# One-key-set attention of the first layer: another score tile, and sums and division at other places

### Which function is being tuned?

```python
x = x + _L0_attn_ref(_layernorm(x, axis=-1), Wq, Wkv, null_kv, Wout)   # x: 8 x 128 x 128
...
q = (x @ Wq).reshape(b, n, 16, 64).transpose(0, 2, 1, 3) * 64 ** -0.5
kv = x @ Wkv                                                            # 64 columns
kv = concatenate([broadcast_to(null_kv, (b, 1, 64)), kv], axis=1)
sim = einsum('bhid,bjd->bhij', q, kv)
sim = where(causal_mask, -max, sim)
attn = softmax(sim)
out = einsum('bhij,bjd->bhid', attn, kv)
return out.transpose(0, 2, 1, 3).reshape(b, n, 1024) @ Wout
```

### Which lines change?

The stage gets its norm inside, in one block with everything else, and the loop is written out. Score matmuls take one head each, with 64 rows of queries against the 64 rows of the keys, in two row halves and two banks; the null key is column 128 of the keys, so its score is column 128 of the tile. DVE takes the maximum and turns it into a bias; ACT takes the exponential of each head out of PSUM, with this bias and with a sum as second output. DVE inverts the sums, POOL multiplies the weights by them ahead of the turn, and the product with the values has the values as the 64-column weights and gives its result turned already, so the turns of the output and the product behind it are gone. The values have the null row subtracted; the null row's own part of the output is one product added to `x` at the start. The copies of the turned weights go to ACT and DVE by turns. The score tiles have three pairs of banks; projections and the first two units are interleaved.

```diff
-def multi_query_attention(nc, g, w, st):
...
+def multi_query_attention(nc, g, w, st):
+    NH, DH, Q = 16, 64, 4
+    UNITS = B * NH // Q
+    SCALE = DH ** -0.5
+    W = T + 2
+    norm = Norm(nc, g, st)
+    qT, kvT, kv = st.sb("qT", [128, NH // 2, TOK]), st.sb("kvT", [128, B, W]), st.sb("kv", [T, B, DH])
+    causal, null_wide = st.sb("causal", [T, W], BF16), st.sb("null_wide", [128, T])
...
+    bank = g.bank
...
+    def both_banks(s):
+        k = 2 * (s % 3)
+        return g.banks[:, k:k + 2, 0:2 * W].rearrange("p a (j c) -> p a j c", c=W)[:, :, :, 0:T + 1]
...
+        @block.gpsimd
+        def _(pool):
+            norm.set_power(pool)
+            nc.gpsimd.memset(causal[:, T:W], 0.0)
+            nc.gpsimd.tensor_copy(causal[:, 0:T], g.causal_bf[:, 0, :]).then_inc(null_ready, 1)
+            pool.wait_ge(w.loaded, 16)
+            nc.gpsimd.tensor_tensor(kvT[:, :, T], bc(w["null2"][:, 0], 1, B), bc(w["null2"][:, 1], 1, B), ALU.add)
+            nc.gpsimd.tensor_tensor(kvT[:, :, T + 1], bc(w["null2"][:, 0], 1, B), bc(w["null2"][:, 1], 1, B), ALU.add)
+            nc.gpsimd.tensor_tensor(null_wide[:], bc(w["null2"][:, 0], 1, T), bc(w["null2"][:, 1], 1, T),
+                                    ALU.add).then_inc(null_ready, 1)
+            norm.invert(pool, 0)
+            norm.invert(pool, 1)
+            for m in range(UNITS):
+                pool.wait_ge(inverted, m + 1)
+                nc.gpsimd.tensor_tensor(p[:, m % 4, :, 0:T], p[:, m % 4, :, 0:T], bc(inv[:, m % 4, :], 2, T),
+                                        ALU.mult).then_inc(normed, 1)
+        @block.tensor
+        def _(pe):
+            def make(i, lhsT, half):
+                if i >= 4:
+                    await_kept(pe, i - 4)
...
+                last.then_inc(made, 1)
+            def scores(s):
+                n, q, k = s // 4, s % 4, 2 * (s % 3)
+                if s == 0:
+                    pe.wait_ge(null_done, 2)
+                    await_kept(pe, Q0[1])
+                    await_kept(pe, Q0[0])
+                if s == 1:
+                    await_kept(pe, Q0[2])
+                    await_kept(pe, Q0[3])
+                if s == 2:
+                    await_kept(pe, 19)
+                    await_kept(pe, VAL1)
+                if s >= 3:
+                    pe.wait_ge(exped, s - 2)
+                for a in range(2):
+                    nc.tensor.matmul(bank[k + a][:, 0:2 * W], g.ident_bf[:], bc(causal[:], 1, 2), start=True, stop=False,
+                                     skip_group_check=True)
+                for j in range(2):
+                    for a in range(2):
+                        last = nc.tensor.matmul(bank[k + a][:, j * W:(j + 1) * W],
+                                                qT[64 * a:64 * a + 64, 2 * q + j, n * T:(n + 1) * T],
+                                                kvT[64 * a:64 * a + 64, n, :], start=False, stop=True,
+                                                skip_group_check=True)
+                last.then_inc(scored, 1)
+            def turn(m):
+                pe.wait_ge(normed, m + 1)
+                if m >= 1:
+                    await_pT(pe, m - 1)
+                for i in range(Q):
+                    last = nc.tensor.transpose(tps[:, i * T:(i + 1) * T], p[:, m % 4, i, 0:T], g.ident)
+                last.then_inc(turned, 1)
+            def mix(m):
+                await_pT(pe, m)
+                if m >= 1:
+                    pe.wait_ge(oT_kept, m)
+                if m >= 3:
+                    pe.wait_ge(added, (m - 1) // 2)
+                for a in range(2):
+                    last = nc.tensor.matmul(oT_bank[64 * a:64 * a + 64, :], kv[:, m // 4, :],
+                                            pT[:, m % 3, 2 * a * T:2 * (a + 1) * T], start=True, stop=True)
+                last.then_inc(mixed, 1)
+            def project(h):
+                pe.wait_ge(oT_kept, min(2 * h + 3, UNITS))
+                if h >= 1:
+                    pe.wait_ge(added, h)
+                for m in (2 * h, 2 * h + 1):
+                    for j in range(2):
+                        pair = 2 * (m % 4) + j
+                        last = nc.tensor.matmul(out_bank, oT[:, m % 4, j * T:(j + 1) * T],
+                                                w["wout"][:, pair * D:(pair + 1) * D],
+                                                start=(m % 2 == 0 and j == 0), stop=(m % 2 == 1 and j == 1))
+                last.then_inc(projected, 1)
+            pe.wait_ge(w.loaded, 16)
+            pe.wait_ge(null_ready, 2)
+            for j in range(NH // 2):
+                last = nc.tensor.matmul(bank[0][:, 0:D], null_wide[:], w["wout"][:, j * D:(j + 1) * D],
+                                        start=(j == 0), stop=(j == NH // 2 - 1))
+            last.then_inc(null_done, 1)
+            norm.turn(pe, 0, part(0))
+            pe.wait_ge(kept_act, 1)
+            make(KV0, w["wkv2"], 0)
+            make_queries(Q0[0])
+            norm.turn(pe, 1, part(3))
+            make_queries(Q0[1])
+            make_queries(Q0[2])
+            make_queries(Q0[3])
+            make_values(VAL0, 0)
+            scores(0)
+            make_queries(Q0[4])
+            make_queries(Q0[5])
+            make_queries(Q0[6])
+            scores(1)
+            make_queries(Q0[7])
+            make(KV1, w["wkv2"], 1)
+            for i in Q1:
+                make_queries(i)
+            make_values(VAL1, 1)
+            for s in range(2, UNITS + 6):
+                if s % 2 == 1 and 0 <= s - 7:
+                    project((s - 7) // 2)
+                if s < UNITS:
+                    scores(s)
+                if 0 <= s - 4 < UNITS:
+                    mix(s - 4)
+                if s - 2 < UNITS:
+                    turn(s - 2)
+        @block.scalar
...
+            def weigh(s):
+                act.wait_ge(shifted, s + 1)
+                if s >= 4:
+                    act.wait_ge(turned, s - 3)
+                k = 2 * (s % 3)
+                for a in range(2):
+                    for j in range(2):
+                        i = 2 * a + j
+                        last = nc.scalar.activation(p[:, s % 4, i, 0:T + 1], bank[k + a][:, j * W:j * W + T + 1], ACT.Exp,
+                                                    bias=shift[:, s % 4, i:i + 1], scale=SCALE,
+                                                    accum_out=sums[:, s % 4, i:i + 1])
+                last.then_inc(exped, 1)
+            def keep_turned(m):
+                act.wait_ge(turned, m + 1)
+                if m >= 3:
+                    act.wait_ge(mixed, m - 2)
+                nc.scalar.activation(pT[:, m % 3, :], tps[:], ACT.Copy).then_inc(pT_kept_act, 1)
+            norm.square(act, 0)
+            norm.square(act, 1)
+            keep_hT(0)
+            keep_queries(Q0[0])
+            keep_hT(1)
+            keep_queries(Q0[2])
+            keep_queries(Q0[4])
+            weigh(0)
+            keep_queries(Q0[6])
+            keep_queries(Q1[0])
+            weigh(1)
+            keep_queries(Q1[2])
+            keep_queries(Q1[4])
+            keep_queries(Q1[6])
+            for s in range(2, UNITS + 2):
+                if s < UNITS:
+                    weigh(s)
+                if s % 2 == 0:
+                    keep_turned(s - 2)
+        @block.vector
+        def _(dve):
...
+                nc.vector.tensor_tensor(kv[:, 4 * half:4 * half + 4, :], rows_of(part(i)[:, 0:4 * DH], 4),
+                                        bc(w["null_row"][:, 0:DH], 1, 4), ALU.subtract).then_inc(kept_dve, 1)
+            def find_shift(s):
+                dve.wait_ge(scored, s + 1)
+                nc.vector.tensor_reduce(top[:, s % 4, :].rearrange("p (a j) -> p a j", a=2), both_banks(s), X, ALU.max)
+                dve.drain()
+                nc.vector.tensor_scalar(shift[:, s % 4, :], top[:, s % 4, :], -SCALE, None, ALU.mult).then_inc(shifted, 1)
+            def invert(m):
+                dve.wait_ge(exped, m + 1)
+                nc.vector.reciprocal(inv[:, m % 4, :], sums[:, m % 4, :]).then_inc(inverted, 1)
+            def keep_turned(m):
+                dve.wait_ge(turned, m + 1)
+                if m >= 3:
+                    dve.wait_ge(mixed, m - 2)
+                nc.vector.tensor_copy(pT[:, m % 3, :], tps[:]).then_inc(pT_kept_dve, 1)
+            def keep_mixed(m):
+                dve.wait_ge(mixed, m + 1)
+                if m >= 4:
+                    dve.wait_ge(projected, (m - 4) // 2 + 1)
+                nc.vector.tensor_copy(oT[:, m % 4, :], oT_bank).then_inc(oT_kept, 1)
+            def add(h):
+                dve.wait_ge(projected, h + 1)
+                nc.vector.tensor_tensor(g.x[:, h // 2, :], g.x[:, h // 2, :], out_bank, ALU.add).then_inc(added, 1)
+            norm.center(dve, 0)
...
+            nc.vector.tensor_tensor(g.x[:], g.x[:], bc(bank[0][:, 0:D], 1, B), ALU.add).then_inc(null_done, 1)
+            keep_keys(KV0, 0)
+            keep_queries(Q0[1])
```

(106 more changed lines are left out.)

203 lines of the change are left out of this document (removed).

### Where does the old version spend its time?

The page is one execution under the profiler, slowest core; times in us unless marked ns, Lnnn a source line. Parts: engine busy times, 40 slices in busy tenths (PEclk is TensorE's granted clock), DMA queues, the critical chain, the costliest instruction groups (busy, mean ns, idle before and its releaser), DMA issues. The chain is left out here.

```text
span 1574.2 us, 24800 instructions
## 1 busy us (share of the span) xinstructions
PE 1247.6 (79%) x9007; PEld 814.7 (52%) x9008; DVE 902.8 (57%) x1989; ACT 730.8 (46%) x1316; POOL 325.2 (21%) x360
## 2 busy tenths in 40 slices
PE   5999797357697997487776874769789979797998
PEld 2788364136455564144653651755544434364776
DVE  3688473765666445686678568445634455474211
ACT  2344363341265323477568554436566633363442
POOL 0222200003220002346356251022000034300000
PEclk9899698565788997786997997688989989598999
DMA  6000000020000000000000000015036910000000
GB/s 262 1 1 0 1 2 1 0 83 1 0 1 2 0 1 1 0 1 1 1 1 1 1 1 1 2 72 228 2 78 124 202 31 1 0 2 2 1 1 14
DMA packets 15200, 44.28 MB, mean 28 GB/s; under 512 B 1872, under 2 KB 4976, under 8 KB 14448
## 3 DMA queue, kind: packets, MB, share of 16 engines
q1 hardware_dynamic: 15088, 42.80, 9.4%
HBM read 42.01 MB, written 0.79 MB: 27 GB/s over the span
## 5 line engine op out<-in xcount | busy, mean ns | idle before, releaser
L745 DVE TENSOR_REDUCE L_xattn_top<-banks 128x4 f32<-128x512 f32 x128 | 80.6, 671 | 54.9 <-PE banks L603 54.9
L750 DVE TENSOR_TENSOR L_xattn_p<-banks,L_xattn_top 128x512 f32<-128x512 f32 x128 | 82.5, 686 | 4.8
L700 ACT ACTIVATE L_xattn_p<-L_xattn_p 128x512 f32<-128x512 f32 x128 | 75.8, 630 | 18.1 <-DVE L_xattn_p L750 18.1
L708 ACT ACTIVATE L_xattn_pT<-banks 128x512 f32<-128x512 f32 x128 | 69.7, 595 | 20.1 <-PE banks L616 20.1
L603 PE MATMUL banks<-L_xattn_ks,L_xattn_qT 32*128 32x512 f32 x256 | 76.6, 702 | 1.6 <-ACT L_xattn_qT L689 1.6
L492 PE MATMUL banks<-w_const,h 128*128 128x128 f32 x96 | 24.0, 407 | 66.1 <-DVE h L487 66.1
L1277 DVE TENSOR_TENSOR L_ffn_a<-L_ffn_a,L_ffn_share 128x512 f32<-128x512 f32 x64 | 39.9, 687 | 60.1 <-DMA L_ffn_share<-L_ffn_shares 57.6
L616 PE MATMUL banks<-w_const,L_xattn_p 128*128 128x128 f32 x512 | 69.5, 278 | 5.2 <-ACT L_xattn_p L700 5.2
L476 POOL MEMSET norm_power<- 128x8 f32 x12 | 1.3, 105 | 344.7 <-POOLq L79 322.7
L1189 PE MATMUL banks<-L_ffn_a,region_a 128*128 128x512 f32 x136 | 67.5, 601 | 5.2 <-DVE L_ffn_a L1277 5.2
L1520 ACT ACTIVATE L_ffn_aT<-banks,L_ffn_shift 128x512 f32<-128x512 f32 x64 | 43.3, 687 | 58.9 <-PE banks L1470 57.3
(11 more groups left out here) (518 smaller groups left out, 3187.2 us busy)
## 6 DMA issues: line engine op xcount, KB each, us to landing
L_ffn_share<-L_ffn_shares SPq DMA_DIRECT2D x32, 512.0 KB, 10.2
region_b<-in_L_ffn SPq DMA_DIRECT2D x1, 6216.0 KB, 29.8
region_a<-in_L_ffn SPq DMA_DIRECT2D x1, 4416.0 KB, 14.6
region_b<-in_L_attn SPq DMA_DIRECT2D x1, 3150.5 KB, 10.2
region_a<-in_L_ffn SPq DMA_DIRECT2D x1, 3080.5 KB, 21.8
region_b<-in_L_attn SPq DMA_DIRECT2D x1, 1633.5 KB, 10.5
region_b<-in_L_xattn SPq DMA_DIRECT2D x1, 835.0 KB, 11.3
w_tables<-in_tables SPq DMA_DIRECT2D x1, 832.0 KB, 14.2
```

Of the source, the lines that this page charges most:

```text
L700: nc.scalar.activation(p[:, m % 4, :], p[:, m % 4, :], ACT.Exp, scale=scale).then_inc(exped, 1)
L708: nc.scalar.activation(pT[:, n % 2, 2 * (P % 2) + e, :], tps[e][:], ACT.Copy).then_inc(pT_kept, 1)
L745: nc.vector.tensor_reduce(top[:, i, :], rows_of(score[i][:], 4), X, ALU.max)
L750: nc.vector.tensor_tensor(rows_of(p[:, i, :], 4), rows_of(score[i][:], 4), bc(top[:, i, :], 2, T), ALU.subtract).then_inc(centered, 1)
```

### How fast was the old version?

| | |
|---|---|
| time, median of 3 runs | 1576.84 us (1575.34 to 1582.71) |
| the profiled execution's own time | 1576.1 us |
| its span in the profile | 1574.2 us |
| mean granted TensorE clock | 0.857 of full speed |
| PE busy | 1247.6 us, 79% |
| PEld busy | 814.7 us, 52% |
| DVE busy | 902.8 us, 57% |
| ACT busy | 730.8 us, 46% |
| POOL busy | 325.2 us, 21% |
| the attention's norm begins / the next stage's first instructions | 12.6 us / 160.1 us |

### Did it help?

Change in run time: -1.6%.

The changed kernel takes 1549.78 us (median of 4 runs, 1547.48 to 1556.17) against 1576.17 us of the kernel before on the same chips (4 runs): 26.4 us less, ratio 0.9835 with a 95% interval of 0.9809 to 0.9861. The forecast was 1541 us, 36 us less.

A forecast was written before the change was run, and what follows sets the result against it. PE was taken to bound the loop; at 2.5 us a unit, last scores come at 40.5 + 30 x 2.5 = 115.5 us and the next stage at 124 instead of 160.1, 36 us less: 1541 us, range 1526 to 1560.

The forecast's parts named there:

- PE bounds the loop: In the loop before, PE is the limit: busy 19.42 of 20 us at full clock, against DVE's 16.43.
- matmuls on halves of the array overlap: In the loop, pairs of score and product matmuls work on different array halves at once; part of PE's estimated 2.3 us.
- The 32-row matmuls: Rows of the profile before, cited as showing overlap: 702 ns each, but 76.6 us for 256 of them.
- PE's work of 2.3 us a unit: In the changed loop, without output turns and half the product's instructions, PE was estimated at 2.3 us a unit.
- With it I take 2.5 us a unit: Loop period after the change, allowing for the chain: 2.5 us a unit, against 3.15 before.
- the chain from scores to turn: Scores over maximum, inversion and POOL to the turn one step later: about 2.8 us, nearly filling PE's room.
- The sum of the ends: Stage times: third scores at about 40.5 us, last at 115.5, next stage at 124 instead of 160.1.
- the stretch of null-key products goes, and two units are done among the projections: Ahead of the loop, the 40 to 50 us stretch goes; third scores come at about 40.5 us.
- The prices of the other engines: Per unit in the loop: ACT four exponentials and half a copy 1.35 us, sums up to 0.8; DVE 2.1; POOL 1039 ns.
- The way to the other side: PE pauses in the loop, clock 0.61, 3.8 us a unit, kernel about 1585 us; chance 0.03 for slower by over 0.5%.

### Why was the prediction right in direction and 10 us too large?

The forecast was 36 us less, the measurement 26.4 us less. The main cause of the measured gain: PE is the limit of this stage's loop before and after, and its own work for a unit of four heads fell from 3.09 to 2.53 us (the turns of the output 0.22 us, the product with the values 0.26, the scores 0.13, against 0.05 more for the turns of the weights), the period from 3.28 to 2.75 us. The 29 units of the steady part are 14.8 us shorter in the two traces. The other large part, 9.8 us, is time ahead of the loop that went, 5.1 us of it the products for the null key's scores.

**That PE bounds the loop: right.** With the output projection's sums moved to a bank of their own, PE was busy 20.00 of 20 us and a unit took 2.49 us. With the exponential's sums left out, ScalarE lost 2.1 us of work in 20 us and the period stayed at 2.75 us (one run and its trace).

**That matmuls on halves of the array overlap: right, and it carries the change.** With all score matmuls on one row half, eight instructions took 1.09 us instead of 0.64 and the stage 12.8 us more. With both value products on one column half, four took 1.01 us instead of 0.58 and the stage 6.0 us more. Without either overlap PE's work for a unit would be about 3.4 us (an estimate: 1.40 for causal part and scores, 1.01 for the product, 0.49 and 0.50 for turns and projection), more than the 3.09 of the kernel before: the smaller tiles by themselves would have made PE slower. The Trainium skill says in "TensorEngine Tiling (Array Packing)", Tiling Modes, that tiles work independently and can load weights and multiply at the same time. The traces agree, with 0.64 against 1.09 us and 0.58 against 1.01. The 32-row matmuls that the prediction took as its ground were not tried.

**PE's work of 2.3 us a unit: 0.2 too low.** It measured 2.53 us: the scores with their causal part 0.96, the turns 0.49, the product with the values 0.58, the projection 0.50. The prediction gives 2.3 as one estimate, so which part it had too low cannot be told.

**The step that failed: "With it I take 2.5 us a unit", on the ground that the chain from scores to turn nearly fills the room.** The chain set nothing. From the start of a unit's scores to the end of POOL's product it measured 5.3 and 6.4 us by turns and not 2.8, and even the longer one ended 0.35 us ahead of the turns that wait for it:

```profile
82.08 0.72 PE L387 MATMUL banks<-L_attn_kvT,L_attn_qT 64*128 64x130 f32 x8
...
87.42 1.04 POOL L346 TENSOR_TENSOR L_attn_p<-L_attn_p,L_attn_inv 128x512 f32<-128x512 f32 x1 [2.42 <-DVE L_attn_inv L531]
...
88.81 0.66 PE L398 MATMUL banks<-w_const,L_attn_p 128*128 128x128 f32 x4
```

The period was 2.75 us because, on top of its own 2.53, PE waits 0.44 us in every two units ahead of the projection: the projection's sums share a PSUM bank with the value products, and its wait asks that a third unit's result, too, has been copied out of it. The forecast did not name this bank; the prediction looked at what each engine does and at one chain, not at which results share a bank. It is luck that the 0.2 us added to PE's work for the chain come near the 0.22 us a unit that this wait costs; the 0.25 us that were missing in the forecast period are nearly all PE's own work. With a bank of its own the wait was gone, and PE alone set the 2.49 us. Of the reason for such waits the Trainium skill says in "PSUM — Partial Sum Buffer", PSUM bank collisions raise a hardware error, that two engines may not be on one bank and quadrant (32 partitions) at once, at other addresses of it either; no run here shows that. What the runs show is its price: the own bank made the stage 9.1 us shorter and the kernel 6.7 us faster by the medians, 1543.12 us.

**The sum of the ends.** Forecast and trace differ by 13.4 us at the start of the next stage (124 against 137.4 us), in three pieces:

| | forecast | trace | off by |
|---|---|---|---|
| third unit's scores begin | 40.5 | 45.0 | 4.5 |
| from there to the last scores | 75 | 78.8 | 3.8 |
| from there to the next stage | 8.5 | 13.7 | 5.2 |

The loop was least wrong, in part because 30 intervals were counted where there are 29. The opening was 4.5 us longer: the norm began 0.7 us later than in the kernel before, the first weight loads of the projections came 0.86 us apart instead of 0.43, the two projections of the values took 1.0 us each, and the third unit's scores waited 0.6 us for the last copy. The end was 5.2 us longer, and here the shared bank counts again: with nothing else to fill in, value product, copy, projection and addition follow one another. In the changed kernel the last additions are 4.0 and 2.8 us apart, behind projections like this one:

```profile
131.91 1.16 PE L419 MATMUL banks<-region_b,L_attn_oT 128*128 128x128 f32 x8 [0.52 <-DVE L_attn_oT L543]
133.54 0.65 PE L408 MATMUL banks<-L_attn_pT,L_attn_kv 128*64 128x256 f32 x4 [0.47 <-DVE x L547]
134.71 1.16 PE L419 MATMUL banks<-region_b,L_attn_oT 128*128 128x128 f32 x8 [0.52 <-DVE L_attn_oT L543]
```

With the own bank the stretch from the last maximum to the next stage was 10.5 instead of 12.6 us, so the bank explains 2.1 of the 5.2. From the last scores on it was still 11.6 us with the own bank, against the 8.5 of the forecast: the last units' own way to the end had been put down too short.

**That the stretch of null-key products goes, and two units are done among the projections: right.** With the products left out of the kernel before, its stage was 5.2 us shorter (ratio 0.9963, 0.9947 to 0.9979). With the first two units put back behind the projections, the changed stage took 1.9 us more, 0.5 of it ahead of the third unit's maximum, and part of it is a granted clock of 0.53 from 44 to 50 us. The remaining 4.2 of the 9.8 us were not tried one by one.

**The prices of the other engines: near enough.** POOL's product 1042 ns against 1039; the maximum 696 ns against 679; four exponentials with their sums 1.38 us, inside the 1.04 to 1.84 allowed. VectorE's work came to 1.8 us a unit (12.93 of 20 us) where 2.1 had been put down.

**The way to the other side, a granted clock of 0.61 in the loop: did not come.** It was 1.00 in every stretch from 20 to 130 us of the trace after.

### What carries over to other kernels?

When a change lets parts of an engine's array or more buffers work at once, count the PSUM banks afterwards, and ask of every wait whether it is for data or for a bank: two results that share a bank take turns, in the steady part (0.22 us a unit here) and once more, bare, in the tail. Here a third pair of banks for the scores bought nothing, and one of its banks given to the projection made the stage 9.1 us shorter. Smaller matmul tiles pay only where both halves are at work; price them once with one half alone, since by themselves they would have cost PE about 3.4 us a unit here, against 3.09 with the full tiles. And cut a stage at marks that both traces have, opening, steady part and tail, before judging any of them.

### What did the runs show of the hardware?

Two row halves overlap whether their matmuls alternate or come two by two: 0.64 and 0.65 us for eight 64x130 float32 instructions, but 1.09 us when all are on one half. An instruction there costs 0.136 us on one half, more than the 0.12 us of a full-height one with 128 columns.

After a pause of 1.96 us at the head of the loop PE's granted clock was 0.53 from 44 to 50 us (the run with the first two units behind the projections), though PE was busy 4.88 of these 6 us. In the changed kernel, with PE busy 3.69 us of the same six and a pause of 1.71 us among them, it stayed at 1.00:

```profile
40.00:44.00 4.00, 4.00 (x16) 2.09 (x14) 1.92 (x4) 1.22 (x3) 1.04 (x1) 1.00 0.00 0
44.00:50.00 6.00, 3.69 (x36) 2.63 (x34) 2.76 (x8) 2.99 (x16) 1.04 (x1) 1.00 0.01 1
```

The column of the granted clock does not tell all: it reads 1.00 from 20 to 40 us in the changed kernel, and yet the first weight loads of the projections, where each is followed by 512 columns, come 0.86 us apart, twice the 0.43 us of later ones. The kernel before shows the same from 22.77 to 24.48 us. Why is not shown.

```profile
22.49 0.34 PEld L354 LDWEIGHTS banks<-hT,region_b 128*128 128x128 f32 x1 [0.52 <-issue]
23.34 0.34 PEld L354 LDWEIGHTS banks<-hT,region_b 128*128 128x128 f32 x1 [0.52 <-issue]
```

A sum as second output of an exponential is an instruction of its own, 204 ns long, and lengthens four exponentials of 129 columns from 1.15 to 1.51 us, from the first start to the last end.
